# First attention with keys on partitions: scores transposed, row maximum through two small transposes, sums by a ones column

## Chip, cores and metric

One core of one Trainium2 chip runs the whole program in one launch. The metric is the device time of that core in microseconds; lower is better.

## The reference, cut to what matters

Two layers of a perceiver block on x of shape (2, 64, 512) with a context of shape (2, 1024, 128): cross attention, self attention and a mixture of experts, twice, each with a layer norm in front. The change lies in the first cross attention:

```python
q_hk = (hidden_q @ Wq.T).reshape(b, s, H, K)
q_big = jnp.einsum('bshk,hkq->bshq', q_hk, w_kc_q)
kv_rope = kv_c * cos[None] + _rotate_half(kv_c) * sin[None]
q_r = jnp.einsum('bshq,hqr->bhsr', q_big, W_qr)
k_r = jnp.einsum('bld,hdr->bhlr', kv_rope, W_kr)
scores = jnp.einsum('bhsr,bhlr->bhsl', q_r, k_r)
attn = jax.nn.softmax(scores, axis=-1)
ctx_c = jnp.einsum('bhsl,bld->bhsd', attn, kv_rope)
ctx_lat = jnp.einsum('bhsd,hkd->bshk', ctx_c, w_kc_kv)
out = ctx_lat.reshape(b, s, H * K) @ Wo.T
...
def weight_quant(w):
    scale = jnp.maximum(jnp.mean(jnp.abs(w)), EPS)
    return jax.lax.stop_gradient(jnp.sign(w) * scale - w) + w
```

Here b = 2, s = 64 queries, 16 heads, 1024 keys of 128 numbers. `weight_quant` belongs to the self attention that follows: each of its four weights is needed as its signs and the mean of its absolute values.

## The kernel before

Everything is fp32. Each engine has its own hand-written list of instructions (`block.tensor`, `block.vector`, `block.scalar`, `block.gpsimd`, `block.sync`) and works through it strictly in order; semaphores (`wait_ge`, `then_inc`) tie the lists together. Nothing is scheduled by a planner: where an instruction stands in its engine's list is where it runs.

The projections are multiplied into one matrix per head first, so that a score is a product of `qk_x` (128 numbers by queries) and `kvT` (128 numbers by keys), the context after rope, transposed. The first attention is cut into 16 units (`UNITS`): a unit is one batch and two heads, so 128 rows of queries and 1024 keys, in eight chunks of 128 (`J`). Units of even number are of batch 0, of odd number of batch 1. Two pairs of PSUM banks hold scores: banks 0 and 1 for even units, 2 and 3 for odd ones.

A unit before the change:

- `scores` (L1027, products at L1037): queries on partitions; two products of 512 keys each. An fp32 product runs as two passes, so the trace counts four.
- `row_max` on VectorE (L657, L659): the negated maximum of 1024 scores in each row.
- `exp_unit` on ScalarE (L434, L438): exponential with that maximum as bias, and the row sums by the accumulator.
- `prob_transposes` on TensorE (L1041, L1049): eight transposes of 128 x 128, into banks 4 and 5; `probT_copy` copies one half on ScalarE (L446) and one on VectorE (L666).
- `context_products` (L1052, L1060): eight products, sixteen passes, summed over the chunks of keys into bank 6.
- `ctx_scale` on VectorE (L668): reciprocal of the sums (L670) and scaling (L674); `result_transpose` on TensorE (L1063, L1069); `ctxT_copy` on ScalarE (L451).

TensorE's loop (L1101) runs these skewed: in pass i the scores of unit i, the result transpose of unit i-3, the context product of unit i-2, the probability transposes of unit i-1. Between the units stand the quantised weights of the next attention: VectorE sums their absolute values (L693) and ScalarE takes their signs (L471), in six pieces of 512 or 1024 columns (`we_parts`), after they have come in from `e0_d` (L313). When all units are through, `latent_values` (L1071, four heads at a time) and `output_product` (L1123, products at L1128) end the attention; the sums of the weights are reduced over partitions between them (L1137).

Other lines that the trace's rows show: L630, L637 and L684 are copies of the stage before that VectorE still makes during the first units; L613 and following is rope; L595 and L599 are a layer norm and the copy of its transpose, L962 its four transposes, L954 TensorE's filler products; L715, L856, L902, L944 and L570 belong to later stages.

Of the kernel before, what the change touches and what calls it, by code (L numbers as in the profile page):

```python
# [20 lines left out]
P = 128  # L21
# [7 lines left out]
J = L // P  # L29
# [19 lines left out]
D_N = 19968  # L49
# [5 lines left out]
def build(nc, x_in, consts_d, rope_d, ctx_d, ctx64_d, wr_d, wq_d, wkr_d, wb_d, e0_d, gatew_d, ring_d, e1_d, b1_d,  # L55
          xpos_d, gn_d, decay_d, f1gu_d, f1s_d, f1d_d, router_d, escale_d, amp_d, out_d):
    with ExitStack() as stack:
# [44 lines left out]
        def wqr(g):  # L102
# [15 lines left out]
        kvr = rd[:, 13824:15872].rearrange("p (b j d) -> p b j d", b=B, j=J)  # L118
        kvT = rd[:, 15872:17920].rearrange("p (b l) -> p b l", b=B)
        qk_x = rd[:, 17920:19968].rearrange("p (b h s) -> p b h s", b=B, h=H0)  # L120

        prob_x = [ra[:, 1024 * i:1024 * i + 1024].rearrange("p (j l) -> p j l", j=J) for i in range(2)]
        probT_x = [ra[:, 2048 + 1024 * i:3072 + 1024 * i].rearrange("p (j r) -> p j r", j=J) for i in range(2)]
# [91 lines left out]
        rs_x = sv[:, 28:44]  # L215
# [44 lines left out]
        s_ps, mx_done, exp_done, pt_ps, pt_sb0, pt_sb1, ctx_ps, ctx_sb, cT_ps, cT_sb, lat_ps, lat_sb0, lat_sb1, o_ps = map(  # L260
            sem, ("s_ps", "mx_done", "exp_done", "pt_ps", "pt_sb0", "pt_sb1", "ctx_ps", "ctx_sb", "cT_ps", "cT_sb", "lat_ps",
                  "lat_sb0", "lat_sb1", "o_ps"))
        asum_done, sign_done, wsum_ps, wscale_done = map(sem, ("asum_done", "sign_done", "wsum_ps", "wscale_done"))
# [89 lines left out]
        def _(pool):  # L353
# [26 lines left out]
            rstd_of(0)  # L380
            pool.wait_ge(ld_ctx, 2 * 16)
# [38 lines left out]
        def _(act):  # L420
# [13 lines left out]
            def exp_unit(u):  # L434
                act.wait_ge(mx_done, u + 1)
                if u >= 2:
                    act.wait_ge(pt_ps, 2 * (u - 1))
                act.activation(prob_x[u % 2].rearrange("p j l -> p (j l)"),  # L438
                               ps[:, 2 * (u % 2):2 * (u % 2) + 2, :].rearrange("p a n -> p (a n)"), ACT.Exp,
                               bias=mx_x[:, u:u + 1], accum_out=rs_x[:, u:u + 1]).then_inc(exp_done, 1)  # L440

            def probT_copy(u):
                act.wait_ge(pt_ps, 2 * u + 1)
                if u >= 2:
                    act.wait_ge(ctx_ps, u - 1)
                act.activation(probT_x[u % 2][:, 0:4, :].rearrange("p j r -> p (j r)"), ps[:, 4, :],  # L446
                               ACT.Copy).then_inc(pt_sb0, 1)
# [11 lines left out]
            for i in range(UNITS + 3):  # L459
                if i < UNITS:  # L460
                    exp_unit(i)
                if 1 <= i <= UNITS:
                    probT_copy(i - 1)
                if i == UNITS + 2:
                    latT_copy(0)
                if i >= 3:
                    ctxT_copy(i - 3)
                if 6 <= i < 12:
                    _, a0, a1 = we_parts[i - 6]
                    act.wait_ge(asum_done, i - 5)  # L470
                    act.activation(we[:, a0:a1], we[:, a0:a1], ACT.Sign).then_inc(sign_done, 1)  # L471
            latT_copy(2)

# [108 lines left out]
        def _(dve):  # L582
# [73 lines left out]

            def row_max(u):  # L657
                dve.wait_ge(s_ps, u + 1)
                dve.tensor_reduce(mx_x[:, u:u + 1], ps[:, 2 * (u % 2):2 * (u % 2) + 2, :].rearrange("p a n -> p (a n)"),  # L659
                                  AX.X, ALU.max, negate=True).then_inc(mx_done, 1)  # L660

            def probT_copy(u):
                dve.wait_ge(pt_ps, 2 * u + 2)
                if u >= 2:
                    dve.wait_ge(ctx_ps, u - 1)
                dve.tensor_copy(probT_x[u % 2][:, 4:8, :].rearrange("p j r -> p (j r)"), ps[:, 5, :]).then_inc(pt_sb1, 1)  # L666

            def ctx_scale(u):  # L668
# [3 lines left out]
                if u >= 1:  # L672
                    dve.wait_ge(cT_ps, u)
                dve.tensor_scalar(xn[:, 0:P], ps[:, 6, 0:P], rr_x[:, u:u + 1], None, ALU.mult).then_inc(ctx_sb, 1)  # L674

            for i in range(UNITS + 2):
                if i < UNITS:
                    row_max(i)
# [895 lines left out]
```

## Time and profile before

| | us |
|---|---|
| median of three runs | 393.11 |
| lowest and highest | 391.56, 394.54 |
| the profiled execution, its own time | 391.82 |
| its span in the trace | 390.0 |
| TensorE busy in the span | 374.0 (96%) |
| VectorE busy | 151.9 (39%) |
| ScalarE busy | 85.4 (22%) |

The span runs from the first to the last instruction in the trace; the 1.8 us between it and the execution's own time lie outside. All times in the text that are points in time count from the span's start. Busy shares are means over stages with different limits, so the stage of the first attention is read by itself below.

### The profile page before, as it was taken

The page shows a single profiled execution, that of the slowest core. Times are in us where ns is not written, and L with a number is a line of the kernel's source. Part 1 is how long each engine was busy: PE and PEld are TensorE (multiplying, and loading weights), DVE is VectorE, ACT ScalarE, POOL GpSimd, SP SyncE. Part 2 cuts the span into 40 slices and gives each one's busy share as a digit, 9 for nine tenths or more (in the row PEclk, how much of TensorE's full clock was granted, in tenths as well). Part 3 has the DMA queues.
Part 4 walks back from the last instruction along what each step waited for, and adds up shares of the span by engine and source line. Part 5 has one row for each costly group of instructions (what it writes and reads, how often), then busy time and mean ns, then how long its engine had stood idle before and what let it go on. Part 6 is the DMA issues. An engine that isn't in the chain of part 4 may idle for free.

```text
span 390.0 us, 5266 instructions
## 1 busy us (share of the span) xinstructions
PE 374.0 (96%) x2173; PEld 231.6 (59%) x2173; DVE 151.9 (39%) x324; ACT 85.4 (22%) x168; POOL 24.6 (6%) x46
## 2 busy tenths in 40 slices
PE   8879999999999999999999999999889999899997
PEld 6879677777795576665434344443265546564456
DVE  2074556676531245343222222222264244653221
ACT  1002334665330005002312212121102024110011
POOL 1060000000000100101000000000020100000210
PEclk9999999999999999999999999999999999999999
DMA  7999999500006000241999889899499600000000
GB/s 285 424 426 445 414 428 422 220 1 0 2 0 244 0 2 2 86 185 43 376 352 348 335 321 372 306 355 440 198 398 424 257 0 2 0 2 0 0 0 27
DMA packets 7654, 79.41 MB, mean 204 GB/s; under 512 B 976, under 2 KB 1744, under 8 KB 2640
## 3 DMA queue, kind: packets, MB, share of 16 engines
q1 hardware_dynamic: 7632, 79.09, 50.9%
q8 instruction: 17, 0.28, 0.3%
q14 instruction: 5, 0.04, 0.0%
HBM read 78.82 MB, written 0.26 MB: 203 GB/s over the span
## 4 chain that ended last, share of the span: by engine, by line
PE 83%; DVE 8%; DMA 5%; SPq 1%; POOL 1%; issue 1%; ACT 0%; POOLq 0%; DVEq 0%
PE ps L1292 10%; PE ps L1420 9%; PE ps L1037 7%; PE ps L1060 7%; DMA ra<-in_wq 5%; PE ps L1319 4%; PE ps L1317 4%; PE ps L1364 4%; PE ps L1128 4%; PE ps L1049 3%; PE ps L1324 3%; PE ps L1279 3%; PE ps L1252 3%; PE ps L1235 2%; PE ps L1173 2%; PE ps L987 2%
## 5 line engine op out<-in xcount | busy, mean ns | idle before, releaser
L1292 PE MATMUL ps<-rd,ra 128*64 128x384 f32 x224 | 39.2, 492 | 0.0
L954 PE MATMUL ps<-ones 128*128 128x256 bf16 x301 | 38.2, 279 | 1.0 <-POOL ones L371 1.0
L954 PEld LDWEIGHTS ps<-ones 128*128 128x128 bf16 x301 | 29.6, 100 | 8.1 <-issue 3.2
L1060 PEld LDWEIGHTS ps<-rd,ra 128*128 128x128 f32 x256 | 29.9, 192 | 4.4 <-issue 4.1
L1060 PE MATMUL ps<-rd,ra 128*128 128x128 f32 x256 | 31.3, 275 | 0.0
L1037 PE MATMUL ps<-rd 128*128 128x512 f32 x64 | 30.2, 594 | 0.0
L1292 PEld LDWEIGHTS ps<-rd,ra 128*64 128x64 f32 x224 | 14.8, 136 | 25.6 <-issue 25.6
L1420 PE MATMUL ps<-rd,xnT 128*128 128x512 f32 x64 | 28.0, 594 | 0.0
L438 ACT ACTIVATE ra<-ps,sv 128x1024 f32<-128x1024 f32 x16 | 17.8, 1115 | 35.9 <-DVE sv L659 35.9
L828 DVE COPY xnT<-ps 128x512 f32<-128x512 f32 x14 | 9.7, 692 | 38.8 <-PE ps L1319 38.8
L659 DVE TENSOR_REDUCE sv<-ps 128x1 f32<-128x1024 f32 x16 | 19.6, 1223 | 10.7 <-PE ps L1037 10.7
L814 DVE SCALAR_TENSOR_TENSOR ra<-ra,ps 128x192 f32<-128x192 f32 x14 | 5.0, 354 | 40.5 <-ACT ra L515 40.5
L1420 PEld LDWEIGHTS ps<-rd,xnT 128*128 128x128 f32 x64 | 11.9, 190 | 14.2 <-issue 14.2
L987 PE MATMUL ps<-xnT,ra 128*128 128x128 f32 x128 | 15.3, 277 | 3.7 <-DMA ra<-in_wq 3.7
L515 ACT ACTIVATE ra<-ps 128x192 f32<-128x192 f32 x14 | 4.6, 331 | 61.0 <-PE ps L1292 61.0
L987 PEld LDWEIGHTS ps<-xnT,ra 128*128 128x128 f32 x128 | 14.6, 192 | 4.4 <-DMA ra<-in_wq 4.4
L1049 PE MATMUL ps<-cst,ra 128*128 128x128 f32 x128 | 16.6, 273 | 0.0
L1324 PE MATMUL ps<-xnT,ra 128*128 128x512 f32 x28 | 14.5, 601 | 1.4 <-DVE xnT L828 1.4
L1319 PE MATMUL ps<-rd,ra 128*128 128x512 f32 x28 | 15.8, 645 | 0.0
L1037 PEld LDWEIGHTS ps<-rd 128*128 128x128 f32 x64 | 10.9, 190 | 7.8 <-issue 7.6
L1317 PE MATMUL ps<-rd,ra 128*64 128x512 f32 x56 | 15.1, 618 | 0.0
L1364 PE MATMUL ps<-rb,xnT 128*128 128x512 f32 x32 | 14.3, 595 | 0.2 <-DVE xnT L599 0.2
(232 smaller groups left out, 488.5 us busy)
## 6 DMA issues: line engine op xcount, KB each, us to landing
rd<-in_ring SPq DMA_DIRECT2D x16, 2304.0 KB, 9.1
rd<-in_f1gu SPq DMA_DIRECT2D x8, 1024.0 KB, 13.2
rb<-in_wb SPq DMA_DIRECT2D x1, 5120.0 KB, 34.3
ra<-in_e SPq DMA_DIRECT2D x2, 2560.0 KB, 14.7
rb<-in_b SPq DMA_DIRECT2D x1, 5120.0 KB, 20.4
ra<-in_wr SPq DMA_DIRECT2D x4, 1152.0 KB, 18.0
ra<-in_wq SPq DMA_DIRECT2D x4, 1024.0 KB, 15.8
ra<-in_f1s SPq DMA_DIRECT2D x1, 2048.0 KB, 25.8
```

What stands on the lines that cost most here:

```text
L659: dve.tensor_reduce(mx_x[:, u:u + 1], ps[:, 2 * (u % 2):2 * (u % 2) + 2, :].rearrange("p a n -> p (a n)"), AX.X, ALU.max, negate=True).the ...
L954: pe.matmul(ps[:, bank, 0:256], idle[:, 0:P], idle, start=True, stop=True)
L987: ins = pe.matmul(ps[:, g % 2, h * P:(h + 1) * P], wq_x(g)[:, c, h * P:(h + 1) * P], xnT[:, c, :], start=(c == 0), stop=(c == C - 1))
L1037: ins = pe.matmul(ps[:, 2 * (u % 2) + half, :], rows, kvT[:, u % 2, half * 512:half * 512 + 512], start=True, stop=True)
L1049: ins = pe.transpose(ps[:, 4 + half, j * P:(j + 1) * P], prob_x[u % 2][:, 4 * half + j, :], ident)
L1060: ins = pe.matmul(ps[:, 6, 0:P], probT_x[u % 2][:, j, :], kvr[:, u % 2, j, :], start=(j == 0), stop=(j == J - 1))
L1292: ins = pe.matmul(ps[CAP * e:CAP * e + CAP, 2 + p % 2, 0:2 * I0].rearrange("p (g n) -> p g n", g=2), moe_xq[q % 2][:, c, CAP * e4:CAP * e4 ...
L1317: pe.matmul(ps[CAP * e:CAP * e + CAP, 4, :], hT[:, 0, CAP * e:CAP * e + CAP], slot_down[j][:, e, :], start=True, stop=False)
L1319: pe.matmul(ps[:, 4, :], hT[:, 1, :], slot_down[j][:, 2, :], start=False, stop=True).then_inc(dn_done, 1)
L1324: return pe.matmul(ps[:, 7, :], moe_hT_even[(p - DENSE) // 2 % 2][:, 2 + p % 2, :], moe_y, start=False, stop=last)
L1364: ins = pe.matmul(ps[:, t, :], xnT[:, c, :], w_ret[:, c, t, :], start=(c == 0), stop=(c == C - 1))
L1420: ins = pe.matmul(ps[:, bank, 0:n], xnT[:, c, :], w[:, c, lo:lo + n], start=(c == 0), stop=(c == C - 1))
```

## The change

Scores now have the keys on partitions: for each chunk of 128 keys a product of `kvT` and the unit's queries, eight products of 128 columns. The exponential then gives the transposed probabilities that the context product needs, and the eight transposes and their copies go. The row maximum now runs across partitions and chunks. `partial_max` (VectorE) takes the maximum over the eight chunks, reading PSUM with a step of 128 elements; TensorE transposes the 128 x 128 result (`partial_max_transpose`); `row_max` (VectorE) takes the negated maximum of each row; TensorE transposes it, broadcast along the free axis, so that all partitions have it (`max_broadcast`); ScalarE copies it to SBUF (`max_copy`); VectorE adds it to the scores and writes to SBUF (`subtract_max`); ScalarE takes the exponential in place (`exp_unit`).

The row sums come from a column of ones that GpSimd writes once behind the 128 columns of each chunk of the context (`kv1`, products of 129 columns). `ctx_reciprocal` stays on VectorE; `ctx_scale` moves to ScalarE. The absolute sums of the weights move from VectorE to ScalarE (`weight_sums`), which then has twelve pieces, one in each pass from 4 to 15. The probabilities have three buffers instead of two. The order at the end of the stage is written out anew.

```diff
-        kvr = rd[:, 13824:15872].rearrange("p (b j d) -> p b j d", b=B, j=J)
...
+        kv1 = rd[:, 13824:15888].rearrange("p (b j d) -> p b j d", b=B, j=J)
+        kvr = kv1[:, :, :, 0:P]
...
+        probT_x = [ra[:, 1024 * i:1024 * i + 1024].rearrange("p (j r) -> p j r", j=J) for i in range(3)]
+        abs_x = ra[:, 3072:4096]
+        part_mx = xn[:, P:2 * P]
+        max_bc = [xn[:, 256:384], xn[:, 384:512]]
...
             rstd_of(0)
+            link(pool.memset(kv1[:, :, :, P:P + 1], 1.0))
...
             def exp_unit(u):
-                act.wait_ge(mx_done, u + 1)
-                if u >= 2:
-                    act.wait_ge(pt_ps, 2 * (u - 1))
...
+                act.wait_ge(sub_done, u + 1)
+                p = probT_x[u % 3].rearrange("p j r -> p (j r)")
+                act.activation(p, p, ACT.Exp).then_inc(exp_done, 1)
+
+            def ctx_scale(u):
+                act.wait_ge(rec_done, u + 1)
+                if u >= 1:
+                    act.wait_ge(cT_ps, u)
+                act.activation(xn[:, 0:P], ps[:, 6, 0:P], ACT.Copy, scale=rr_x[:, u:u + 1]).then_inc(ctx_sb, 1)
...
+            def weight_sums(k):
+                if k == 0:
+                    act.wait_ge(ld_e0, 16)
+                m, a0, a1 = we_parts[k]
+                act.activation(abs_x[:, 0:a1 - a0], we[:, a0:a1], ACT.Abs,
+                               accum_out=asum[:, k // 4, m:m + 1]).then_inc(quant_done, 1)
+
+            def weight_signs(k):
+                _, a0, a1 = we_parts[k]
+                act.wait_ge(quant_done, 2 * k + 1)
+                act.activation(we[:, a0:a1], we[:, a0:a1], ACT.Sign).then_inc(quant_done, 1)
+
+            def max_copy(u):
+                act.wait_ge(maxT_ps, 2 * u + 2)
+                if u >= 2:
+                    act.wait_ge(sub_done, u - 1)
+                act.activation(max_bc[u % 2], ps[:, 5, 0:P], ACT.Copy).then_inc(max_sb, 1)
+
+            for i in range(UNITS + 1):
+                if i >= 1:
+                    max_copy(i - 1)
+                    exp_unit(i - 1)
+                if i >= 3:
+                    ctxT_copy(i - 3)
+                if i >= 2:
+                    ctx_scale(i - 2)
+                if 4 <= i < 16:
+                    (weight_sums, weight_signs)[i % 2](i // 2 - 2)
+            latT_copy(0)
+            ctx_scale(UNITS - 1)
+            ctxT_copy(UNITS - 2)
             latT_copy(2)
+            ctxT_copy(UNITS - 1)
...
+            def unit_scores(u):
+                return ps[:, 2 * (u % 2):2 * (u % 2) + 2, :].rearrange("p a (j r) -> p (a j) r", j=4)
+
+            def partial_max(u):
+                dve.wait_ge(s_ps, u + 1)
+                dve.tensor_reduce(part_mx, unit_scores(u).rearrange("p j r -> p r j"), AX.X, ALU.max).then_inc(max_done, 1)
+
             def row_max(u):
...
+                dve.wait_ge(maxT_ps, 2 * u + 1)
+                dve.tensor_reduce(mx_x[:, u:u + 1], ps[:, 4, 0:P], AX.X, ALU.max, negate=True).then_inc(max_done, 1)
+
+            def subtract_max(u):
+                dve.wait_ge(max_sb, u + 1)
+                if u >= 3:
+                    dve.wait_ge(ctx_ps, u - 2)
+                dve.tensor_tensor(probT_x[u % 3], unit_scores(u), max_bc[u % 2].unsqueeze(1).broadcast_to([P, J, P]),
+                                  ALU.add).then_inc(sub_done, 1)
+
+            def ctx_reciprocal(u):
                 dve.wait_ge(ctx_ps, u + 1)
...
+                dve.reciprocal(rr_x[:, u:u + 1], ps[:, 6, P:P + 1]).then_inc(rec_done, 1)
 
             for i in range(UNITS + 2):
+                if 1 <= i <= UNITS:
+                    subtract_max(i - 1)
                 if i < UNITS:
-                    row_max(i)
+                    partial_max(i)
                 if i == 0:
                     bw_copy(GROUPS - 1)
                 if i == 1:
                     qk_copy(GROUPS - 1)
                     dve.wait_ge(c64T_ps, 1)
                     dve.tensor_copy(ctx64T[:, :], ps[:, 7, 0:P]).then_inc(c64T_ready, 1)
+                if i < UNITS:
+                    row_max(i)
                 if i >= 2:
-                    ctx_scale(i - 2)
-                if 1 <= i <= UNITS:
-                    probT_copy(i - 1)
...
+                    ctx_reciprocal(i - 2)
...
                 if u >= 2:
-                    pe.wait_ge(exp_done, u - 1)
+                    pe.wait_ge(sub_done, u - 1)
                 rows = qk_x[:, u % 2, 2 * (u // 2):2 * (u // 2) + 2, :].rearrange("p h s -> p (h s)")
...
+                for j in range(J):
+                    if j == 4 and u:
+                        max_broadcast(u - 1)
+                    ins = pe.matmul(ps[:, 2 * (u % 2) + j // 4, P * (j % 4):P * (j % 4) + P],
+                                    kvT[:, u % 2, P * j:P * j + P], rows, start=True, stop=True)
                 ins.then_inc(s_ps, 1)
 
-            def prob_transposes(u):
+            def partial_max_transpose(u):
+                pe.wait_ge(max_done, 2 * u + 1)
+                if u == 0:
+                    pe.wait_ge(bw_sb, GROUPS)
+                pe.transpose(ps[:, 4, 0:P], part_mx, ident).then_inc(maxT_ps, 1)
+
+            def max_broadcast(u):
+                pe.wait_ge(max_done, 2 * u + 2)
+                if u:
+                    pe.wait_ge(max_sb, u)
+                pe.transpose(ps[:, 5, 0:P], mx_x[:, u:u + 1].broadcast_to([P, P]), ident).then_inc(maxT_ps, 1)
...
+                    ins = pe.matmul(ps[:, 6, 0:P + 1], probT_x[u % 3][:, j, :], kv1[:, u % 2, j, :],
+                                    start=(j == 0), stop=(j == J - 1))
...
-            for i in range(UNITS + 3):
-                if i < UNITS:
-                    scores(i)
+            for i in range(UNITS):
+                scores(i)
...
+                if i >= 2:
+                    context_products(i - 2)
                 if i >= 3:
                     result_transpose(i - 3)
...
+                partial_max_transpose(i)
+            max_broadcast(UNITS - 1)
+            context_products(UNITS - 2)
+            result_transpose(UNITS - 3)
+            latent_values(0)
+            context_products(UNITS - 1)
+            result_transpose(UNITS - 2)
+            latent_values(1)
+            latent_values(2)
+            result_transpose(UNITS - 1)
```

TensorE in one unit of the loop, before: scores (`rd`), result transpose (`xn`), context product, probability transposes (`ra`), each with the semaphores that it waits for.

```order
L1037 MATMUL ps<-rd 128x512 [waits exp_done,qk_sb]
L1037 MATMUL ps<-rd 128x512
L1069 MATMUL ps<-cst,xn 128x128 [waits cT_sb,ctx_sb]
L1060 MATMUL ps<-rd,ra 128x128 [waits ctx_sb,pt_sb1,pt_sb0]
L1060 MATMUL ps<-rd,ra 128x128 x7
L1049 MATMUL ps<-cst,ra 128x128 [waits pt_sb0,exp_done]
L1049 MATMUL ps<-cst,ra 128x128 x3
L1049 MATMUL ps<-cst,ra 128x128 [waits pt_sb1]
L1049 MATMUL ps<-cst,ra 128x128 x3
```

And of the change, in the same place: L1056 are the scores, L1070 the broadcast of the maximum of the unit before (`sv`), L1079 the context product, L1089 the result transpose, L1064 the transpose of the unit's partial maximum.

```order
L1056 MATMUL ps<-rd 128x128 [waits sub_done,qk_sb]
L1056 MATMUL ps<-rd 128x128 x3
L1070 MATMUL ps<-cst,sv 128x128 [waits max_sb,max_done]
L1056 MATMUL ps<-rd 128x128 x4
L1079 MATMUL ps<-rd,ra 128x129 [waits ctx_sb,exp_done]
L1079 MATMUL ps<-rd,ra 128x129 x7
L1089 MATMUL ps<-cst,xn 128x128 [waits cT_sb,ctx_sb]
L1064 MATMUL ps<-cst,xn 128x128 [waits max_done]
```

The scores are eight instructions with the broadcast in their middle, the result transpose stands behind the context product, and the last instruction of a unit waits for a maximum of the scores that were made in the same unit.

ScalarE in two units with weight pieces, before: a sign of the weights (L471), exponential (L438), copy of transposed probabilities (L446), copy of the transposed result (L451), next sign.

```order
L471 ACTIVATE ra<-ra 128x1024 [waits asum_done]
L438 ACTIVATE ra,sv<-ps,sv 128x1024 [waits pt_ps,mx_done]
L446 ACTIVATE ra<-ps 128x512 [waits ctx_ps,pt_ps]
L451 ACTIVATE ra<-ps 128x2x64 [waits cT_ps]
L471 ACTIVATE ra<-ra 128x512 [waits asum_done]
```

And of the change: the copy of the broadcast maximum (L474), exponential (L440), copy of the transposed result (L450), scaling of the context (L446), a sign (L468), and the next unit to its sum (L462).

```order
L474 ACTIVATE xn<-ps 128x128 [waits sub_done,maxT_ps]
L440 ACTIVATE ra<-ra 128x1024 [waits sub_done]
L450 ACTIVATE ra<-ps 128x2x64 [waits cT_ps]
L446 ACTIVATE xn<-ps,sv 128x128 [waits cT_ps,rec_done]
L468 ACTIVATE ra<-ra 128x512 [waits quant_done]
L474 ACTIVATE xn<-ps 128x128 [waits sub_done,maxT_ps]
L440 ACTIVATE ra<-ra 128x1024 [waits sub_done]
L450 ACTIVATE ra<-ps 128x2x64 [waits cT_ps]
L446 ACTIVATE xn<-ps,sv 128x128 [waits cT_ps,rec_done]
L462 ACTIVATE ra,att_st<-ra 128x1024
```

A piece of weight work stands between the scaling of a context and the next copy of a maximum, and each unit in the middle of the stage has one.

## Rows read from the trace of the kernel before

**Rows 1.** Chain of waits, last units: start us, us, engine, output and line

```profile
100.74 1.72 PE ps L1037 x4
102.57 1.79 PE ps L1060 x16
104.36 0.87 PE ps L1049 x8
105.23 1.73 PE ps L1037 x4
```

**Rows 2.** Busy us (and instructions) by stretch, from first scores to last

```profile
core 0: us, PE busy (x) PEld busy (x) DVE busy (x) ACT busy (x) POOL busy (x), PEclk, DMA share, GB/s
40.70:106.90 66.20, 66.20 (x417) 49.86 (x416) 40.95 (x67) 31.73 (x62) 0.00 (x0) 1.00 0.49 207
```

**Rows 3.** VectorE's instructions by line and shape: busy us, mean ns, idle before

```profile
L715 DVE TENSOR_TENSOR ra<-ps,cst 128x1024 f32<-128x1024 f32 x1 | 1.2, 1225 | 1.2 <-PE ps L1149 1.2
...
L902 DVE TENSOR_REDUCE sv<-ps 128x1 f32<-128x128 f32 x1 | 0.3, 292 | 1.2 <-PE ps L1415 1.2
...
L670 DVE RECIPROCAL sv<-sv 128x1 f32<-128x1 f32 x16 | 2.5, 153 | 0.0
...
L617 DVE TENSOR_TENSOR rd<-rd 128x1024 f32<-128x1024 f32 x2 | 4.4, 2176 | 0.0
...
L856 DVE TENSOR_TENSOR ra<-ps,xpos 128x256 f32<-128x256 f32 x4 | 1.5, 415 | 0.0
...
L944 DVE TENSOR_TENSOR x<-ps,x 128x256 f32<-128x256 f32 x2 | 0.8, 425 | 4.8 <-PE ps L1441 4.8
```

**Rows 4.** Timeline, first units: start us, us, engine, line, operation, shapes

```profile
40.68 1.88 PE L1037 MATMUL ps<-rd 128*128 128x512 f32 x4
...
42.60 1.23 DVE L659 TENSOR_REDUCE sv<-ps 128x1 f32<-128x1024 f32 x1 [0.96 <-PE ps L1037]
...
43.74 0.68 DVE L630 COPY rd<-ps 128x512 f32<-128x512 f32 x1
...
46.30 0.75 DVE L637 COPY rd<-ps 128x256 f32<-128x256 f32 x2
...
47.16 0.68 DVE L666 COPY ra<-ps 128x512 f32<-128x512 f32 x1
```

**Rows 5.** ScalarE's instructions by line and shape, columns as in rows 3

```profile
L471 ACT ACTIVATE ra<-ra 128x1024 f32<-128x1024 f32 x4 | 4.3, 1065 | 0.0
...
L438 ACT ACTIVATION_READ_ACCUMULATOR ra<-ps,sv 128x1 f32 x16 | 3.1, 192 | 0.0
...
L471 ACT ACTIVATE ra<-ra 128x512 f32<-128x512 f32 x2 | 1.3, 636 | 0.0
...
L570 ACT ACTIVATE ra<-ps,sv 128x128 f32<-128x128 f32 x1 | 0.4, 367 | 12.2 <-DVE sv L902 12.2
```

**Rows 6.** Timeline, a unit's ScalarE, output product's start, hand-offs at a layer norm

```profile
77.93 0.59 ACT L446 ACTIVATE ra<-ps 128x512 f32<-128x512 f32 x1
...
78.41 0.28 ACT L451 ACTIVATE ra<-ps 128x128 f32<-128x128 f32 x1
...
117.97 7.03 PE L1128 MATMUL ps<-rb,ra 128*128 128x512 f32 x16
...
135.96 0.55 DVE L595 TENSOR_SCALAR xn<-x,sv 128x512 f32<-128x512 f32 x1 [1.08 <-POOL sv L378]
...
136.56 0.66 PE L962 MATMUL ps<-cst,xn 128*128 128x128 f32 x4 [0.52 <-DVE xn L595]
...
137.06 0.71 PE L954 MATMUL ps<-ones 128*128 128x256 bf16 x5
137.26 0.69 DVE L599 COPY xnT<-ps 128x512 f32<-128x512 f32 x1 [0.75 <-PE ps L962]
```

**Rows 7.** Instructions on the tile of the next attention's weights, and its transfers

```profile
L313 SPq DMA_DIRECT2D ra<-in_e x1: 328/328/328, 31.7 to 31.7; - x1
...
DMA to landing us min/median/max: 9.3/14.7/20.0
```

More of the change, by code:

```diff
@@ L117, in build @@
         wkrT = rd[:, 11264:12288].rearrange("p (j d) -> p j d", j=H0 // 2)
-        kvr = rd[:, 13824:15872].rearrange("p (b j d) -> p b j d", b=B, j=J)
[L119 to L123, printed above, removed]
+        kv1 = rd[:, 13824:15888].rearrange("p (b j d) -> p b j d", b=B, j=J)
+        kvr = kv1[:, :, :, 0:P]
+        kvT = rd[:, 15888:17936].rearrange("p (b l) -> p b l", b=B)
+        qk_x = rd[:, 17936:19984].rearrange("p (b h s) -> p b h s", b=B, h=H0)
+        probT_x = [ra[:, 1024 * i:1024 * i + 1024].rearrange("p (j r) -> p j r", j=J) for i in range(3)]
+        abs_x = ra[:, 3072:4096]
+        part_mx = xn[:, P:2 * P]
+        max_bc = [xn[:, 256:384], xn[:, 384:512]]
         ctxT = ra[:, 4096:6144].rearrange("p (h b s) -> p h b s", h=H0, b=B)
@@ L214, in build @@
         mx_x = sv[:, 12:28]
-        rs_x = sv[:, 28:44]
         rr_x = sv[:, 44:60]
@@ L1033, in scores, with context_products @@
                 if u >= 2:
-                    pe.wait_ge(exp_done, u - 1)
+                    pe.wait_ge(sub_done, u - 1)
                 rows = qk_x[:, u % 2, 2 * (u // 2):2 * (u // 2) + 2, :].rearrange("p h s -> p (h s)")
-                for half in range(2):
-                    ins = pe.matmul(ps[:, 2 * (u % 2) + half, :], rows, kvT[:, u % 2, half * 512:half * 512 + 512],
-                                    start=True, stop=True)
-                ins.then_inc(s_ps, 1)
-            def prob_transposes(u):
-                pe.wait_ge(exp_done, u + 1)
-                for half in range(2):
-                    if u:
-                        pe.wait_ge((pt_sb0, pt_sb1)[half], u)
-                    else:
-                        pe.wait_ge(bw_sb, GROUPS)
-                    for j in range(4):
-                        ins = pe.transpose(ps[:, 4 + half, j * P:(j + 1) * P], prob_x[u % 2][:, 4 * half + j, :], ident)
-                    ins.then_inc(pt_ps, 1)
-            def context_products(u):
-                pe.wait_ge(pt_sb0, u + 1)
-                pe.wait_ge(pt_sb1, u + 1)
+                for j in range(J):
[3 more added lines that the diff above has]
+                                    kvT[:, u % 2, P * j:P * j + P], rows, start=True, stop=True)
+                ins.then_inc(s_ps, 1)
+            def partial_max_transpose(u):
[8 more added lines that the diff above has]
+                pe.transpose(ps[:, 5, 0:P], mx_x[:, u:u + 1].broadcast_to([P, P]), ident).then_inc(maxT_ps, 1)
+            def context_products(u):
+                pe.wait_ge(exp_done, u + 1)
                 if u:
@@ L1059, in context_products @@
                 for j in range(J):
-                    ins = pe.matmul(ps[:, 6, 0:P], probT_x[u % 2][:, j, :], kvr[:, u % 2, j, :], start=(j == 0), stop=(j == J - 1))
+                    ins = pe.matmul(ps[:, 6, 0:P + 1], probT_x[u % 3][:, j, :], kv1[:, u % 2, j, :],
+                                    start=(j == 0), stop=(j == J - 1))
                 ins.then_inc(ctx_ps, 1)
```

64 lines of the change are left out of this document (8 added, 56 removed).

## The prediction

> **What bounds the kernel now.** I read three views: the chain of waits, to see which engine the end hangs on around the change; the busy times by stretch, to see whether that engine has room; and the instructions grouped by shape together with the timeline, for the durations and hand-offs. In the first attention the chain never leaves TensorE from one unit to the next: scores 1.72 us, a result transpose of 0.11 (100.74 + 1.72 to 102.57), the context product 1.79, eight probability transposes 0.87, and the next scores begin 4.49 us after the last ones [rows 1]. Between 40.7 and 106.9 us TensorE is busy for all 66.2 us, VectorE for 41.0 and ScalarE for 31.7, at a granted clock of 1.00 [rows 2]. So a unit costs what TensorE does in it, and nothing of VectorE or ScalarE is on the chain there. The output product, the first thing after this stage that is the same in both kernels, starts at 117.97 us [rows 6]; I work out when it starts afterwards, and everything behind it moves with it, since TensorE leads the chain from there on.
>
> **What the change does to TensorE.** The scores become eight products of 128 columns, sixteen passes like the context product, so 1.79 us instead of 1.72. The eight transposes (0.87) go; two small ones come, 0.11 each. The context product has 129 columns instead of 128, which I cost at nothing (under 0.02 us). Per unit: 1.79 + 1.79 + 3 x 0.11 = 3.91 us instead of 4.49 [rows 1]. If TensorE stayed the bound, sixteen units would give back some 9 us.
>
> **What it does to the round trip.** Before, a unit's softmax had a whole unit of slack. Now each unit has a circle that must close before the next can: subtract (VectorE), partial maximum of the next unit (VectorE), its transpose (TensorE), half of the following scores and the broadcast transpose (TensorE), the copy of the broadcast (ScalarE), next subtract. The partial maximum of unit u stands behind the subtraction of unit u-1 in VectorE's order, so the circle has no slack of its own.
>
> Its pieces: the subtraction is 1024 elements out of PSUM against a broadcast, as in L715, 1.23 us [rows 3]. A following VectorE instruction that needn't wait starts 1.14 us behind the start of a 1.23 us one (42.60 to 43.74) [rows 4], so I take 0.09 off where two stand back to back. The row maximum of 128 elements is L902, 0.29; the reciprocal L670, 0.15 [rows 3]. VectorE to TensorE is 0.05 us (135.96 + 0.55 to 136.56); TensorE to VectorE 0.04 (136.56 + 0.66 to 137.26); I take 0.04 for ScalarE too. Four transposes take 0.66 us, spaced 0.11, so one alone takes 0.33, and the product behind can start 0.17 after it (the group behind the four starts 0.50 after their start) [rows 6]. A copy of 128 columns on ScalarE is 0.28; a ScalarE instruction behind another starts 0.11 before the first one's end (77.93 + 0.59 against 78.41) [rows 6].
>
> The partial maximum reads PSUM with a step of 128 elements, which no row here shows. From below it is the contiguous reduction of 1024 elements, 1.23 us [rows 4]; nothing makes it shorter, since it reads as many elements. From above I take the slowest 1024-element VectorE row, 2.18 us (L617) [rows 3]. The nearest row is L856, which reads every second element of PSUM and writes every second one: 415 ns for 256 elements, against 425 for the contiguous L944 [rows 3]. A step costs nothing there, so I take 1.23. The Trainium skill (Advanced Engine Details and Errata, section Memory Cachelines) speaks against that: PSUM is read in lines of two fp32 values, and two consecutive elements should be contiguous; it says so of matmuls. L856 already takes a new line with each element and pays nothing, so here the trace doesn't bear it out for VectorE; if it held, rival 2 would be the case.
>
> Counted from the start of a subtraction: partial maximum at 1.14, done 2.37; transpose at 2.42; scores from 2.59, half of them (eight passes of 1.79/16 = 0.112) until 3.49; broadcast done 3.76 (0.33 less the 0.06 that only a first one waits); copy from 3.80 to 4.08; next subtraction at 4.12. So a bare unit takes 4.12 us, more than TensorE's 3.91.
>
> **The weight work moved to ScalarE.** In twelve of the units ScalarE now also does the absolute sums or the signs, and it does them in front of the next copy of the maximum. They stand behind the scaling of the context, which waits for a reciprocal, and that stands behind the row maximum on VectorE. So the circle grows a longer arm: transpose at 2.42, done 2.75; row maximum at 2.79; reciprocal at 2.99 (0.29 less 0.09), done 3.14; scaling at 3.18, 0.37 with a pointer operand as in L570 [rows 5], less 0.11 of overlap: 3.44. Then the weight piece. A sign of 1024 columns is 1.065 us (L471), of 512 columns 0.636; the sums cost the same plus the reading of the accumulator, 0.19, of which 0.09 shows [rows 5]. Next copy of the maximum at 4.49 (sum of 1024), 4.40 (sign of 1024), 4.05 (sum of 512) or 3.97 (sign of 512); subtraction 0.32 later. Units: 4.81, 4.72, 4.37 and 4.29 us. Four, four, two and two of them: 19.2 + 18.9 + 8.7 + 8.6 = 55.4 us for twelve units, where the kernel before takes 12 x 4.49 = 53.9. The weights themselves are there: sent at 31.7 us, landed 20.0 us later [rows 7], wanted at about 62. On VectorE their sums had lain beside other work and cost nothing.
>
> **Start and end of the stage.** The first scores start at 40.68 [rows 4] and take 0.07 longer, so the first partial maximum runs from 42.67 to 43.90. The copy behind it (0.68, [rows 4]) ends at 44.49, and the first transpose waits for it, with TensorE idle: transpose at 44.54, half scores until 45.61, broadcast done 45.88, first subtraction at 46.24. In the next unit the row maximum stands behind copies that fill 0.86 us (46.30 to 47.16) [rows 4] but is ready with the half scores: second subtraction at 50.36. Two bare units bring the fourth to 58.60, the twelve the last to 114.04. From there: subtraction 1.23, exponential 1.065, two hand-offs 0.09, context product 1.79, two transposes 0.22, two groups of latent values of eight passes each 1.8: the output product at 120.2 instead of 117.97.
>
> **Sum:** +2.3 us. The profiled execution took 391.82, which gives 394.1; the median of the runs shown is 1.3 higher (393.11; they reach from 391.56 to 394.54), which gives 395.4. I take the middle, 394.7. A measurement of this kernel can tell about 1% from no change, some 4 us, so this is no change that can be told. Its own range is 391.5 to 398: 0.1 us of error in the circle is 1.6 us.
>
> **Rival 1, TensorE stays the bound, or the weight work hides.** If the circle is shorter than I add up, a unit costs 3.91 us: 50.36 + 14 x 3.91 = 105.1 for the last subtraction, the output product at 111.3, 6.7 us earlier: 385 to 386. If only the weight work hides, a unit costs 4.12, and it is 3.7 us earlier: 388 to 389. For it: TensorE has been the bound throughout, and ScalarE is idle for half of the stage [rows 2]. Against it: ScalarE works strictly in the order written, and the piece stands in front of the copy.
>
> **Rival 2, the strided read is slow.** At 2.18 us instead of 1.23 every unit's circle grows by 0.95, sixteen times 15 us: 409. It lies wholly on VectorE's part of the circle, where nothing covers it. It decides from 0.1 us a unit on, since with 1.6 us more the change is slower by 1%. For it: no row reads PSUM at so wide a step. Against it: L856. The rule of the Trainium skill (Advanced Engine Details and Errata, section Memory Cachelines) would have it so.
>
> **Rival 3, the hand-offs are dearer.** The circle with weights crosses engines six times. At 0.10 us each instead of 0.04, 0.36 us a unit in some 14 units: 5 us, 399 to 400. For it: TensorE's waiting instruction must also load its weights behind the wait. Against it: the transposes at 136.56 are just such a case and took 0.05.
>
> **Chances.** Forecast 0.50, rival 1 0.18, rival 2 0.14, rival 3 0.18. Faster by over 1% is most of rival 1: 0.16. Slower by over 1% is rival 2, most of rival 3 and the forecast's upper tail: 0.32. The rest, 0.52, is within 1%. The range leaves out the far half of rival 1 and nearly all of rival 2: 387 to 402.
>
> **What would show it.** Right: the chain of waits in this stage passes through VectorE and ScalarE in every unit; TensorE has idle time in front of the small transpose in units with a weight piece; units 4.1 us apart without weights and 4.7 to 4.8 with the large pieces; the partial maximum at 1.23 us. Wrong: units 3.9 us apart with TensorE at 66 of 66 us as before (rival 1); a partial maximum of 1.4 us or more (rival 2); gaps of 0.1 us at the engine changes (rival 3).

## Result, and the profile after

The changed kernel takes 395.92 us (median of 20 runs, 393.42 to 397.91), the kernel before 392.93 (20 runs, 391.44 to 394.54). The ratio is 1.0081 with a 95% interval of 1.0063 to 1.0099: about 3.2 us slower, and within 1%. The profiled execution took 394.67 us with a span of 392.6, against 391.82 and 390.0 before.

The chain of waits in one unit of the first attention, with a sign of 1024 columns in it (start us, us, engine, output and line; it answers to [rows 1]):

```profile
90.17 1.23 DVE ra L690
91.40 1.14 DVE xn L680
92.54 0.04 issue
92.58 0.34 PE ps L1064
...
92.95 0.04 DVE sv L684
...
93.16 0.17 DVE sv L695
...
93.37 0.24 issue
93.61 1.05 ACT ra L468
94.66 0.18 ACT xn L474
...
94.86 1.22 DVE ra L690
```

Before, this chain never left TensorE. Now a unit passes through VectorE (subtraction L690, partial maximum L680), touches TensorE only with the small transpose L1064, goes on to the row maximum and the reciprocal (L684, L695) and ends with ScalarE's sign and copy of the maximum (L468, L474). From one subtraction to the next it is 94.86 - 90.17 = 4.69 us. The short lines called "issue" are hand-offs; the one of 0.24 us is the rest of the scaling (L446) until the sign behind it starts. The other units with a weight piece go the same way, those with a sum over L462 instead of L468. In the bare units the view leaves the chain on TensorE (from 53.23 to 61.44 us it never leaves it); what tells there comes with the experiments and in the last section. Over the whole span the chain is 18% VectorE and 4% ScalarE, from 8% and 0% before, and TensorE's share is 67%, from 83%.

Busy times from the first scores on (it answers to [rows 2]):

```profile
core 0: us, PE busy (x) PEld busy (x) DVE busy (x) ACT busy (x) POOL busy (x), PEclk, DMA share, GB/s
40.40:109.00 68.60, 61.86 (x527) 58.19 (x526) 41.65 (x63) 34.16 (x71) 0.00 (x0) 1.00 0.49 204
```

TensorE was busy for all of this stretch before; now it stands still for 68.60 - 61.86 = 6.74 us of it, at the same granted clock of 1.00. VectorE and ScalarE are still busy for only 61% and 50% of the time: so no engine's total fills the stretch, and the circle of waits is left as the bound. The experiments test that.

What TensorE waits for from 40 to 121 us (instruction and what released it: us in total, times, longest):

```profile
PE ps L1064 <- DVE xn L680: 5.6, 10, 0.9
PE ps L1064 <- DVE rd L648: 1.4, 1, 1.4
PE ps L1079 <- ACT xn L446: 1.1, 2, 0.9
```

The 5.6 us are the small transposes behind the partial maximum: nine of them follow a weight piece and one is the second unit's. The 1.4 is the first unit's transpose behind a copy, the 0.9 is the last unit's context product; both come back below.

The instructions by line and shape (busy us, mean ns of one, idle before and what ended it; it answers to [rows 3, 5]):

```profile
L690 DVE TENSOR_TENSOR ra<-ps,xn 128x1024 f32<-128x1024 f32 x16 | 19.6, 1224 | 21.4 <-ACT xn L474 21.4
L680 DVE TENSOR_REDUCE xn<-ps 128x128 f32<-128x1024 f32 x16 | 19.4, 1215 | 1.0 <-PE ps L1056 1.0
...
L474 ACT ACTIVATE xn<-ps 128x128 f32<-128x128 f32 x16 | 4.3, 270 | 7.7 <-PE ps L1070 7.7
L468 ACT ACTIVATE ra<-ra 128x1024 f32<-128x1024 f32 x4 | 4.2, 1047 | 0.0
```

The partial maximum, whose step of 128 elements no row of before showed, takes 1215 ns. Most of VectorE's idle time in this stage is in front of the subtraction, 21.4 us over sixteen units, and ScalarE's copy of the maximum (L474) ends all of it. (The rest is short, mostly some 0.4 us a unit in front of the row maximum.)

Why the copy is late stands in the timeline of one unit with a sign (start us, us, engine, line, operation, shapes, idle before):

```profile
102.05 0.33 PE L1064 MATMUL ps<-cst,xn 128*128 128x128 f32 x1 [0.65 <-DVE xn L680]
...
102.82 0.37 ACT L446 ACTIVATE xn<-ps,sv 128x128 f32<-128x128 f32 x1 [0.70 <-DVE sv L695]
...
103.08 1.05 ACT L468 ACTIVATE ra<-ra 128x1024 f32<-128x1024 f32 x1
103.12 0.27 PE L1070 MATMUL ps<-cst,sv 128*128 128x128 f32 x1
...
104.03 0.27 ACT L474 ACTIVATE xn<-ps 128x128 f32<-128x128 f32 x1
...
104.33 1.23 DVE L690 TENSOR_TENSOR ra<-ps,xn 128x1024 f32<-128x1024 f32 x1 [1.55 <-ACT xn L474]
```

The broadcast transpose L1070 ends at 103.12 + 0.27 = 103.39, but ScalarE comes to its copy only at 104.03, since the sign stands in front of it. The sign needs nothing of this unit. VectorE waits 1.55 us for the copy.

The two ends of the stage (the same columns; they answer to [rows 4] and to the output product of [rows 6]):

```profile
40.43 1.95 PE L1056 MATMUL ps<-rd 128*128 128x128 f32 x16
...
43.56 0.68 DVE L648 COPY rd<-ps 128x512 f32<-128x512 f32 x1
...
44.38 0.30 PE L1064 MATMUL ps<-cst,xn 128*128 128x128 f32 x1 [1.36 <-DVE rd L648]
...
44.77 1.13 PE L1056 MATMUL ps<-rd 128*128 128x128 f32 x8
...
113.80 1.22 DVE L690 TENSOR_TENSOR ra<-ps,xn 128x1024 f32<-128x1024 f32 x1 [1.55 <-ACT xn L474]
...
115.06 1.06 ACT L440 ACTIVATE ra<-ra 128x1024 f32<-128x1024 f32 x1 [1.29 <-DVE ra L690]
...
116.18 0.36 ACT L446 ACTIVATE xn<-ps,sv 128x128 f32<-128x128 f32 x1
...
116.68 2.02 PE L1079 MATMUL ps<-rd,ra 128*128 128x129 f32 x16 [0.86 <-ACT xn L446]
...
120.55 5.74 PE L1150 MATMUL ps<-rb,ra 128*128 128x512 f32 x13
```

The exponential waits 1.29 us for its subtraction, as in every unit: there ScalarE has room for a piece.

The output product starts at 120.55 instead of 117.97 us: 2.58 later, and the span is 2.6 longer. So the difference of the two profiled executions is there when this stage ends, and what follows only moves with it.

### The profile page after: what moved, and what is told of

Same layout as the page of the kernel before. It is cut to its first block, busy times and chain, and to the rows that moved or that the text cites. A ratio compares the mean times of both kernels' runs of the same rounds, so it can differ in the third digit from the quotient of the medians.

```text
span 392.6 us, 5450 instructions
## 1 busy us (share of the span) xinstructions
PE 369.7 (94%) x2269; PEld 239.0 (61%) x2269; DVE 152.1 (39%) x318; ACT 89.7 (23%) x180; POOL 24.8 (6%) x47
## 4 chain that ended last, share of the span: by engine, by line
PE 67%; DVE 18%; DMA 4%; ACT 4%; issue 3%; POOL 2%; SPq 1%; POOLq 0%; DVEq 0%
PE ps L1314 10%; PE ps L1442 9%; DVE ra L690 4%; DMA rd<-in_rope 4%; DVE xn L680 4%; PE ps L1341 4%; PE ps L1339 4%; PE ps L1386 4%; PE ps L1150 4%; PE ps L1346 3%; PE ps L1301 3%; PE ps L1274 3%; PE ps L1257 2%; PE ps L1056 2%; PE ps L1195 2%
## 5 line engine op out<-in xcount | busy, mean ns | idle before, releaser
L971 PE MATMUL ps<-ones 128*128 128x256 bf16 x301 | 39.6, 286 | 1.0 <-POOL ones L373 1.0
L1056 PE MATMUL ps<-rd 128*128 128x128 f32 x256 | 33.1, 276 | 0.1
L1079 PE MATMUL ps<-rd,ra 128*128 128x129 f32 x256 | 31.4, 275 | 1.1 <-ACT xn L446 1.1
L1056 PEld LDWEIGHTS ps<-rd 128*128 128x128 f32 x256 | 31.0, 192 | 0.3 <-issue 0.3
L1079 PEld LDWEIGHTS ps<-rd,ra 128*128 128x128 f32 x256 | 29.9, 191 | 1.4 <-ACT ra L440 1.0
L690 DVE TENSOR_TENSOR ra<-ps,xn 128x1024 f32<-128x1024 f32 x16 | 19.6, 1224 | 21.4 <-ACT xn L474 21.4
L440 ACT ACTIVATE ra<-ra 128x1024 f32<-128x1024 f32 x16 | 16.9, 1057 | 20.7 <-DVE ra L690 20.7
L680 DVE TENSOR_REDUCE xn<-ps 128x128 f32<-128x1024 f32 x16 | 19.4, 1215 | 1.0 <-PE ps L1056 1.0
```

Source lines behind the costliest of these rows:

```text
L680: dve.tensor_reduce(part_mx, unit_scores(u).rearrange("p j r -> p r j"), AX.X, ALU.max).then_inc(max_done, 1)
L690: dve.tensor_tensor(probT_x[u % 3], unit_scores(u), max_bc[u % 2].unsqueeze(1).broadcast_to([P, J, P]), ALU.add).then_inc(sub_done, 1)
L971: pe.matmul(ps[:, bank, 0:256], idle[:, 0:P], idle, start=True, stop=True)
L1056: ins = pe.matmul(ps[:, 2 * (u % 2) + j // 4, P * (j % 4):P * (j % 4) + P], kvT[:, u % 2, P * j:P * j + P], rows, start=True, stop=True)
L1079: ins = pe.matmul(ps[:, 6, 0:P + 1], probT_x[u % 3][:, j, :], kv1[:, u % 2, j, :], start=(j == 0), stop=(j == J - 1))
```

## The experiments

The theory was that of the forecast: the units are set by the circle over VectorE, TensorE and ScalarE, and the weight work is paid because it stands in front of the copy of the maximum. The rivals were that TensorE is still the bound, that the price lies with something else than the weight work's place, and a slower strided read. All ratios are to the kernel before, with a 95% interval. Units are measured from one subtraction's start to the next; where an edit adds a line, the lines behind it are one higher than in the changed kernel.

**The reciprocal in front of the row maximum.** The sum comes out of the context product as a 129th column and is there early; only VectorE's order makes the scaling wait for the row maximum.

```diff
-                if i < UNITS:
-                    row_max(i)
                 if i >= 2:
                     ctx_reciprocal(i - 2)
+                if i < UNITS:
+                    row_max(i)
```

> Edit: on the changed kernel, VectorE takes the reciprocal of a context's sums in front of the row maximum instead of behind it. Theory (the circle's longer arm: transpose, row maximum, reciprocal, scaling, weight piece, copy of the maximum): the scaling no longer waits for the row maximum, so a weight piece starts some 0.7 us earlier and is done about when the broadcast maximum is; the twelve units with a piece fall from 4.27 to 4.78 us to 4.1 to 4.2, and the kernel is 5 to 6 us faster than the change, 2 to 3 us faster than the kernel before (ratio 0.992 to 0.995). Rival, TensorE's work is the bound: no difference from the change (1.008). Rival, ScalarE's amount of work is the bound: no difference from the change either, since ScalarE does the same work.

Measured: 389.99 us, 0.9934 (0.9907 to 0.9961). A unit with a sign in the timeline:

```profile
90.79 0.16 DVE L695 RECIPROCAL sv<-ps 128x1 f32<-128x1 f32 x1
...
91.27 1.06 ACT L468 ACTIVATE ra<-ra 128x1024 f32<-128x1024 f32 x1
91.30 0.29 DVE L684 TENSOR_REDUCE sv<-ps 128x1 f32<-128x128 f32 x1 [0.35 <-PE ps L1064]
...
92.31 0.28 ACT L474 ACTIVATE xn<-ps 128x128 f32<-128x128 f32 x1
...
92.61 1.22 DVE L690 TENSOR_TENSOR ra<-ps,xn 128x1024 f32<-128x1024 f32 x1 [1.03 <-ACT xn L474]
```

The sign now starts before the row maximum and is done when the broadcast is. Behind the first, units come at 4.09 to 4.10 us; only those with a sum of 1024 columns, which also reads its accumulator, still take 4.25 or 4.26, and the last takes 4.00. Two instructions of VectorE changed places and no engine's work became less.

**The weight work in ScalarE's wait.** The piece of a unit goes behind the copy of the maximum, where ScalarE waits for VectorE's subtraction anyway.

```diff
                 if i >= 1:
                     max_copy(i - 1)
+                if 4 <= i < 16:
+                    (weight_sums, weight_signs)[i % 2](i // 2 - 2)
+                if i >= 1:
                     exp_unit(i - 1)
...
-                if 4 <= i < 16:
-                    (weight_sums, weight_signs)[i % 2](i // 2 - 2)
```

> Edit: on the changed kernel, each weight piece stands between the copy of the maximum and the exponential, where ScalarE waits 1.29 us for the subtraction, instead of in front of the next copy of the maximum. Theory: the pieces (0.62 to 1.14 us) fit into that wait and leave the circle; all units take 4.10 us, the kernel is 5.9 us faster than the change (twelve units from 55.1 to 49.2 us) and 2.5 to 3 us faster than before (ratio 0.993). Rival, ScalarE's or TensorE's amount of work is the bound: no difference from the change (1.008).

Measured: 389.47 us, 0.9931 (0.9904 to 0.9958). Every unit but the first (4.14) and the last (3.80) takes 4.09 to 4.10 us. A unit with a sum of 1024 columns in the timeline:

```profile
91.78 0.28 ACT L474 ACTIVATE xn<-ps 128x128 f32<-128x128 f32 x1 [0.24 <-PE ps L1071]
91.96 1.05 ACT L462 ACTIVATE ra<-ra 128x1024 f32<-128x1024 f32 x1
92.09 1.22 DVE L691 TENSOR_TENSOR ra<-ps,xn 128x1024 f32<-128x1024 f32 x1 [0.95 <-ACT xn L474]
...
92.91 0.19 ACT L462 ACTIVATION_READ_ACCUMULATOR ra<-ra 128x1 f32 x1
...
93.35 1.06 ACT L440 ACTIVATE ra<-ra 128x1024 f32<-128x1024 f32 x1 [0.25 <-DVE ra L691]
```

The sum and the reading of its accumulator end at 92.91 + 0.19 = 93.10, before the subtraction does (92.09 + 1.22 = 93.31), and the exponential still waits 0.25 us for that: the piece costs nothing here.

**Without the weight work.** With the pieces go TensorE's waits for them, behind this stage.

```diff
-                if 4 <= i < 16:
-                    (weight_sums, weight_signs)[i % 2](i // 2 - 2)
...
-            pe.wait_ge(quant_done, 11)
...
-                    pe.wait_ge(quant_done, 12)
+                    pe.wait_ge(ld_e0, 16)
```

> Edit: on the changed kernel, the absolute sums and the signs of the next attention's weights are left out, so the next attention works with the raw weights and empty sums. Theory: the bare circle is left, 4.10 us in every unit; 5.9 us faster than the change, as much as the run that moves the pieces into ScalarE's wait, which means that those pieces are then wholly hidden. Rival, each piece costs its own length wherever it stands: 4 x 1.14 + 4 x 1.05 + 2 x 0.71 + 2 x 0.62 = 11.4 us faster than the change.

Measured: 389.27 us, 0.9904 (0.9876 to 0.9931). Units take 4.09 to 4.10 us (the first 4.14, the last 3.79), as with the pieces in the wait. In the changed kernel the twelve units take 113.80 - 58.69 = 55.11 us; at 4.10 each they take 49.2. So what the change pays for weight work is its place in the order, 5.9 us, and not the 11.4 us of the pieces' own length. What is left is the bare circle, 4.10 us.

**More work on TensorE.** Eight groups of five filler products (bf16, 0.71 us a group in the trace) in front of the small transpose.

```diff
+                if i in (4, 5, 10, 11, 12, 13, 14, 15):
+                    keep_clock(5, 4)
                 partial_max_transpose(i)
```

> Edit: on the changed kernel, TensorE runs five filler products of 256 columns (about 0.107 us each) in front of the transpose of the partial maximum in the eight units with a weight piece of 1024 columns, where the trace shows it idle for 0.56 to 0.65 us. Theory: they fit into the idle time; 0 to 0.5 us slower than the change. Rival, TensorE's amount of work is the bound: 40 x 0.107 = 4.3 us slower than the change (ratio about 1.019).

Measured: 395.93 us, 1.0095 (1.0069 to 1.0122). Two of the eight units, the first of each run of them, became longer, 5.14 and 4.97 us instead of 4.78; the others stayed at 4.69, 4.70 and 4.78. In front of those two the changed kernel's TensorE had no such idle time (the matmuls of its transposes at 61.10 and 87.80 us show none), so the expectation was wrong in counting them among the eight. One of the others in the timeline:

```profile
95.64 1.23 DVE L690 TENSOR_TENSOR ra<-ps,xn 128x1024 f32<-128x1024 f32 x1 [1.55 <-ACT xn L474]
...
97.32 0.71 PE L971 MATMUL ps<-ones 128*128 128x256 bf16 x5
...
98.05 0.33 PE L1064 MATMUL ps<-cst,xn 128*128 128x128 f32 x1
...
100.42 1.23 DVE L690 TENSOR_TENSOR ra<-ps,xn 128x1024 f32<-128x1024 f32 x1 [1.64 <-ACT xn L474]
```

The fillers lie where TensorE waited for the partial maximum: they end at 97.32 + 0.71 = 98.03, the transpose starts at 98.05, and the unit takes 100.42 - 95.64 = 4.78 us as in the changed kernel. In these units TensorE isn't the bound.

**The broadcast earlier, and the bare circle.** The weight work in the wait again, and the broadcast transpose behind six of the score passes instead of eight, so that the copy of the maximum can start up to 0.22 us earlier.

```diff
-                    if j == 4 and u:
+                    if j == 3 and u:
```

> Edit: on the run with the weight pieces in ScalarE's wait, the broadcast transpose of the maximum stands behind three of the eight score products instead of four. Theory (the circle is still the bound at 4.10 us a unit, with one score product of 0.22 us in it too many): the circle falls to 3.88 us, and TensorE's work of 3.91 to 3.95 us becomes the bound; 14 units x 0.16 = 2.3 us faster than without this edit (ratio to the kernel before about 0.987), and TensorE has no idle time in front of the small transpose. Rival, with the weight pieces out of the way TensorE was the bound already: no difference (0.993). Rival, the row maximum is not ready so early and TensorE waits at the broadcast: no difference, and a wait of about 0.1 us or more in front of the broadcast.

Measured: 386.49 us, 0.9842 (0.9810 to 0.9874), units of 3.87 to 3.91 us behind the first (4.14; the last takes 3.83). A unit in its chain of waits:

```profile
73.81 0.11 PE ps L1090
73.92 0.11 PE ps L1065
74.03 0.67 PE ps L1057 x6
74.70 0.11 PE ps L1071
74.81 1.12 PE ps L1057 x10
75.93 1.79 PE ps L1080 x16
77.72 0.11 PE ps L1090
```

The chain is TensorE's alone again, and the unit is 77.72 - 73.81 = 3.91 us, the sum that the prediction gave for TensorE.

**The same alone, on the changed kernel.**

> Edit: on the changed kernel itself, with the weight pieces where the change put them, the broadcast transpose stands behind three score products instead of four (the edit that took 0.2 us off every unit once the pieces were in ScalarE's wait). Theory: in the twelve units with a piece ScalarE comes to the copy of the maximum later than the broadcast does, so the arm over row maximum, reciprocal, scaling and piece decides and nothing is gained there; only the two bare units get 0.2 us shorter: 0.4 us faster than the change, which the measurement can't tell (ratio 1.006 to 1.010). Rival, the way over TensorE is the longest in all units: 14 x 0.2 = 2.8 us faster than the change (1.001).

Measured: 395.62 us, 1.0079 (1.0043 to 1.0115). Bare units fall to 3.87 to 3.90 us, while those with a piece stay at 4.68 to 4.82, 4.35 or 4.36, and 4.26 or 4.27. So in units with a piece the arm over the row maximum, the reciprocal and ScalarE's order decides, and in bare ones the arm over the scores and the broadcast; mending the shorter arm alone gains nothing that can be told.

**The fillers on the version with the broadcast earlier.**

> Edit: on the run with the pieces in ScalarE's wait and the earlier broadcast, the same five filler products on TensorE in the same eight units. Theory: TensorE's work is the bound there now, so they show in full: 40 x 0.107 = 4.3 us slower than without them (ratio to the kernel before about 0.995), where on the changed kernel they cost next to nothing. Rival, the round trip is still the bound: under 1 us.

Measured: 391.04 us, 0.9963 (0.9928 to 0.9998). Seven of the eight units take 4.44 to 4.45 us instead of 3.90, the last 4.37 instead of 3.83: 8 x 0.54 = 4.3 us, where on the changed kernel the same products cost 0.36 + 0.19, about 0.5. One such unit:

```profile
87.46 1.22 DVE L691 TENSOR_TENSOR ra<-ps,xn 128x1024 f32<-128x1024 f32 x1 [0.72 <-ACT xn L474]
...
89.96 0.71 PE L972 MATMUL ps<-ones 128*128 128x256 bf16 x5
...
91.91 1.23 DVE L691 TENSOR_TENSOR ra<-ps,xn 128x1024 f32<-128x1024 f32 x1 [0.72 <-ACT xn L474]
```

**The tail: a miss.** On the version with the broadcast earlier, the second group of latent values goes in front of the last context product, to fill the 0.86 us that TensorE waits there in the changed kernel.

```diff
+            latent_values(1)
             context_products(UNITS - 1)
...
-            latent_values(1)
```

> Edit: on the run with the earlier broadcast, the second group of latent values stands in front of the last context product instead of behind it. Theory: TensorE waits 0.86 us there for the last exponential and the scaling before it (seen in the changed kernel's trace), and the group's 0.9 us fill that wait: 0.8 us faster than without this edit. Rival: the group's inputs come late too, no difference.

Measured: 386.15 us, 0.9845 (0.9813 to 0.9878), the same as without it. From the last subtraction to the output product it takes 6.66 us against 6.75. The wait was no longer there: in the trace without this edit TensorE's previous product ends at 109.23 us, and the scaling that the last context product waits for has ended at 109.04. I had carried a wait over from a trace of a version in which it existed.

**The start: a miss.** On top of that, the last group of the 64-row products before the first scores, and its copy before the first partial maximum.

```diff
+            qkw_products(GROUPS - 1)
...
-                if i == 0:
-                    qkw_products(GROUPS - 1)
...
-                if i < UNITS:
-                    partial_max(i)
                 if i == 0:
                     bw_copy(GROUPS - 1)
+                if i < UNITS:
+                    partial_max(i)
```

> Edit: on the run with the edited tail, the last group of the products whose copy holds up the first small transpose stands in front of the first scores, and VectorE makes that copy in front of the first partial maximum. Theory: the first transpose comes directly behind the first partial maximum; the first scores are 0.45 us later, the wait of 1.4 us in front of the first transpose is 0.7 us shorter: 0.25 us faster than without this edit, which is hardly more than the measurement's noise and is read from the trace. Rival: the shifted copy delays the scores, 0.5 us slower.

Measured: 387.17 us, 0.9876 (0.9839 to 0.9912). From the products ahead of the first scores (40.04 and 40.35 us) to the first subtraction it takes 6.57 us against 6.44. The first transpose comes 0.58 earlier after the first scores (3.37 us instead of 3.95), but the first scores start 0.74 later (1.63 us instead of 0.89 behind the products ahead of them). The wait was exchanged for work in front of the same chain.

## Why the prediction was right

**The sign, the mechanism and the units.** The forecast was that the circle takes over from TensorE. For the units with a piece the chain shows it, and the fillers prove it by an edit: about 0.5 us of cost on the changed kernel, 4.3 on the version where TensorE is the bound. For the bare ones the sign that the prediction named, a chain through VectorE and ScalarE in every unit, did not come; there the fall from 4.10 to 3.90 us by the earlier broadcast shows that the way over the broadcast set the time. The terms of a unit, predicted and measured:

| unit | predicted, us | measured, us |
|---|---|---|
| bare | 4.12 | 4.09 to 4.14 |
| sum of 1024 | 4.81 | 4.78 |
| sign of 1024 | 4.72 | 4.69 |
| sum of 512 | 4.37 | 4.35 |
| sign of 512 | 4.29 | 4.26 to 4.27 |
| TensorE's work in a unit | 3.91 | 3.91 in the chain (broadcast earlier) |

The twelve units with weight work took 55.11 us where 55.4 was predicted, mostly because the pieces are some 0.02 us shorter than the rows of before had them (1.047 for 1.065 where 1024 columns are taken).

**The partial maximum** was taken at 1.23 and takes 1.215 us, no longer than the contiguous reduction of as many elements (L659 of the kernel before, 1.223). Rival 2 falls on that duration alone: a contiguous variant wasn't run.

**The hand-offs** were taken at 0.04 to 0.05 us; the chain has 0.04 from VectorE to TensorE and 0.02 at the other changes. Rival 3 falls for the circle. Two hand-offs to TensorE at the ends of the stage took 0.14 (44.24 to 44.38, 116.54 to 116.68), a case that the prediction hadn't.

**Rival 1** in its first form (TensorE stays the bound) falls with the fillers. Its second form (the weight work hides) falls with the timeline, but both are what the same instructions do in another order: the pieces in the wait give 0.9931, and the broadcast earlier as well gives 0.9842. Its prices came near: 388 to 389 and 385 to 386 us were said for them, and 389.47 and 386.49 were measured, each half a microsecond above.

**The sum** was +2.3 us and the stage, from the first scores to the output product, grew by 2.83 (80.12 us, from 77.29), with 79.52 predicted. Two terms were too small. From the first scores to the second subtraction it took 50.50 - 40.43 = 10.07 us, where 50.36 - 40.68 = 9.68 was predicted. Nearly all of these 0.39 us lie around the first small transpose: it starts 0.14 us behind the copy that it waits for (43.56 + 0.68 = 44.24 to 44.38), where I took 0.05; the products behind it come 0.39 us after it (44.38 to 44.77), where I took 0.17; and the broadcast comes 0.97 us after those (45.74), where I took 0.90. In the third unit the products come 0.16 after the transpose (52.91 to 53.07); what holds up the first isn't settled. And from the last subtraction to the output product it took 6.75 us, where 6.16 was predicted. I let the last context product wait for the exponential alone, which ends at 115.06 + 1.06 = 116.12. It also waits for ScalarE's scaling of the unit before, which stands behind that exponential and ends at 116.18 + 0.36 = 116.54: 0.42 of the 0.59. This wait is missing from the prediction's sum. So +0.39 and +0.59; the two bare units (8.19 for 8.24) and the twelve with pieces took back 0.05 and 0.33. Together 0.60, and 79.52 + 0.60 = 80.12. So the sum is better than its terms: what was left out at both ends, 0.98 us, was partly offset by 0.38 in the units. That the first scores started 0.25 us earlier in this execution (40.43 for 40.68) leaves the 2.58 seen at the output product.

**The median** is 1.2 us above the predicted 394.7. Half of that is these terms: 394.1 was worked out for a profiled execution, and it took 394.67. The other half is the step from there to the median. The prediction took half of the 1.3 us by which the median of before stood above its profiled execution; here the median stands 395.92 - 394.67 = 1.25 above. This step goes with TensorE's granted clock, of which the record has a mean for each run. The seven runs of the changed kernel at 1.00 took 393.42 to 395.29 us, and the profiled one is among them; the seven at 0.995 or 0.996 took 395.20 to 397.88, the six at 0.991 took 397.18 to 397.91. In the trace of the earlier broadcast alone (0.996) the clock lies at 0.50, its lower level of 1.2 GHz, from 26 to 28 us, after TensorE had run nothing from 23 to 25 and well ahead of this stage, which ran at 1.00. Whether the change makes the fall more frequent is open: none of the runs of the kernel before that list their clock is at 0.991.

The prediction also held that a difference of 1% can't be told. With twenty runs a side a smaller one was told: the interval, 1.0063 to 1.0099, leaves out 1.

## What to carry to other kernels

When work is taken off the engine that bounds a stage, add up the round trip of the waits too, with hand-offs and overlaps as the trace has them: 0.6 us of TensorE's work left each unit here and the time rose, because what had slack became a circle. Work that an off-bound engine is to do on the side belongs where that engine waits, or where it is done before the input of the circle's next step arrives, as with the reciprocal in front; it must not hold that step up. The same instructions in another order made 1.008 into 0.984. And a repair is worth only what the version it is put on still waits for: look at that version's own trace first.

## What I had not expected of the hardware

VectorE read PSUM with a step of 128 fp32 elements as fast as without a step: 1215 ns for 1024 elements, 1223 in the contiguous row maximum of the kernel before. The Trainium skill (Advanced Engine Details and Errata, section Memory Cachelines), which says of matmuls that PSUM is read in lines of two fp32 values and wants two consecutive elements contiguous, isn't borne out for this VectorE reduction.

A transpose that stands alone shows as 0.33 us of busy TensorE (L1064), one in a stream advances the chain by 0.11 (L1065 with the broadcast earlier). So in a bare unit of the changed kernel TensorE's matmuls seem busy throughout although the circle sets the time. Two things told the two apart: the fall from 4.10 to 3.90 us by an earlier broadcast, and the row of the weight load (PEld) of the small transpose, which waits for the partial maximum in the changed kernel and not with the broadcast earlier:

```profile
57.00 0.14 PEld L1064 LDWEIGHTS ps<-cst,xn 128*128 128x128 f32 x1 [0.20 <-DVE xn L680]
...
77.56 0.14 PEld L1065 LDWEIGHTS ps<-cst,xn 128*128 128x128 f32 x1
```
